# GELU with its bias from PSUM, and the expert's weights copied by VectorE, in a routed expert layer

## The chip, the cores and the metric

One of the cores of a Trainium2 chip runs the whole program. The metric is the device time of one execution in microseconds (us); the time of the kernel before is the median of three runs.

## What is computed

The reference is one transformer layer on x of shape (4, 1024, 128), all in f32: an adaptive layer norm and a gated linear attention with 16 heads, then a second adaptive norm and a layer of 8 experts of which each of the 4096 tokens uses two. The change touches only the experts. Cut to what matters:

```
h   = layernorm(x) * (1 + cb) + sb              # 4096 rows of 128
w   = softmax(h @ Wg + bg); top 2 of 8 experts, weights normalised
for e in range(8):                               # W1[e] 128x512, W2[e] 512x128
    y_e = gelu(h @ W1[e] + b1[e]) @ W2[e] + b2[e]
out = sum over the two chosen experts of weight * y_e
x   = x + gb * layernorm(out) * gamma + beta ...
```

The kernel computes an expert only for the rows that chose it.

## The kernel before

The attention part writes each token's normalised row twice into a DRAM tensor, `sorted_rows`, at a place that its expert and its rank give, so that rows of one expert lie together. VectorE then works out, for each of NB = 72 blocks of 128 rows, which expert it belongs to (`ebi`) and where it starts (`rbi`). The experts' first weights, both biases and W1 lie in SBUF in one table, `wtab`, with EW = 644 columns an expert: 512 of W1, 4 of b1 (one column for each group of 128 hidden units), 128 of b2. W2 lies in `w2s`.

The expert stage is a loop over the 72 blocks, unrolled by four, with each engine's order written out by hand and semaphores between them. For block i:

- SyncE (`load_rows`, L351) reads the block's start and loads 128 rows into buffer `xg[i % 4]`. It waits until block i-4 has been transposed (`Tx_done`) and its index written (`index_read`).
- TensorE (`pe_block`) transposes the rows of block i (`turn_rows`, L853), multiplies W1 with the rows of block i-1 into a PSUM bank `ps[2 + m]` (`hidden`, L861, four products of 128x128, each two matmul instructions in f32), and multiplies the GELU of block i-2 with W2 (`result`, L870).
- ScalarE copies the expert's 644 columns from `wtab` into `w1e[i % 4]` (`take_expert`, L565; L559 reads the expert's number into a register first) and does the GELU of block i-1 in one instruction of 512 columns, from `h1` in SBUF (`gelu`, L570).
- VectorE (`dve_block`) takes the transposed rows of block i out of PSUM (`take_rows`, L1295), adds b1 to the hidden values of block i-1, from PSUM into `h1` (`bias1`, L1300), writes the index by which block i-2 is scattered (`write_index`, L1288 and L1290), and adds b2 to the result of block i-2 (`bias2`, L1305).
- GpSimd scatters the result of each block by an indirect DMA into `y_rows` (L1491), and in the first 32 blocks, after every fourth, adds beta to one slice of x (`add_beta`, L1483, 128x512).

Other lines that are spoken of: L452 (ScalarE copies four pieces of 128 columns from PSUM with a per-partition scale), L1018 (a VectorE copy within SBUF, 512 columns). After the loop the two results of each token are gathered, combined, normalised and stored; nothing of that is changed.

The index of a block goes out of the same buffer as its rows:

```
def load_rows(i, m):
    row = sp.value_load(rbi[...i...], ...)
    wait(sp, S("Tx_done"), i - 3)
    wait(sp, S("index_read"), i - 3)
    sp.dma_start(xg[m], sorted_rows[bass.ds(row, P), :]).then_inc(S(f"rows_in{m}"), 16)
```

Of the kernel before, what the change touches and what calls it, by code (L numbers as in the profile page):

```python
# [23 lines left out]
I32 = mybir.dt.int32  # L24
U32 = mybir.dt.uint32
ALU = mybir.AluOpType
# [4 lines left out]
P = 128  # L31
# [33 lines left out]
def wait(eng, sem, value):  # L65

    if not (isinstance(value, int) and value <= 0):
        eng.wait_ge(sem, value)


def build(nc, x, wq_t, wk_t, wkv_t, wfu_t, wg2_spread, lnw, wo_t, wg, bg, w1, b1_t, w2, b2, gamma, beta, c_t, wmod,
          consts, out):
    ctx = ExitStack()
    with ctx:
# [137 lines left out]
        def temp(j, like):  # L212
# [22 lines left out]
            total_done eb_ready other_ready index_read rows_in0  # L235
            rows_in1 rows_in2 rows_in3 w1e_ready Tx_done xT_ready mm1_done h1_ready gelu_ready mm2_done y_ready gb_ready centred row_sums
            pair_ready square_ready varC stdC rstdC scaledC beta_added wog_ready""".split()
        s = {n: sem(n) for n in names}

        def S(n):  # L240
            return s[n]
# [127 lines left out]
        def _(act):  # L369
# [187 lines left out]

            def expert(i):
                return act.value_load(ebi[0:1, i:i + 1].bitcast(I32) if isinstance(i, int) else ebi[0:1, bass.ds(i, 1)].bitcast(I32), min_val=0, max_val=E - 1)  # L559

            def take_expert(i, m):

                e = expert(i)
                wait(act, S("y_ready"), i - 3)
                nc.scalar.activation(w1e[m], wtab[:, bass.ds(e * EW, EW)], ACT.Copy).then_inc(S("w1e_ready"), 1)  # L565

            def gelu(i, m):
                act.wait_ge(S("h1_ready"), i + 1)
                wait(act, S("mm2_done"), i - 1)
                nc.scalar.activation(ge[m], h1[m], ACT.Gelu).then_inc(S("gelu_ready"), 1)  # L570

            take_expert(0, 0)
            take_expert(1, 1)
            gelu(0, 0)
            for i in range(2, 4):
                take_expert(i, i)
                gelu(i - 1, (i - 1) % 2)
            with act.Fori(1, NB // 4) as j:
                for m in range(4):
                    take_expert(j * 4 + m, m)  # L580
                    gelu(j * 4 + m - 1, (m - 1) % 2)
            gelu(NB - 1, 1)

# [25 lines left out]
        def _(pe):  # L609
# [245 lines left out]
            def hidden(i, m, m4):  # L855

                pe.wait_ge(S("w1e_ready"), i + 1)
                pe.wait_ge(S("xT_ready"), i + 1)
                wait(pe, S("h1_ready"), i - 1)
                for c in range(FC):  # L860
                    last = nc.tensor.matmul(ps[2 + m][:, c * P:(c + 1) * P], w1e[m4][:, c * P:(c + 1) * P], xTe[m], start=True, stop=True)  # L861
                last.then_inc(S("mm1_done"), 1)
# [31 lines left out]
        def _(dve):  # L894
# [401 lines left out]

            def bias1(i, m, m4):
                dve.wait_ge(S("mm1_done"), i + 1)
                wait(dve, S("gelu_ready"), i - 1)
                V.tensor_tensor(h1[m].rearrange("p (c t) -> p c t", c=FC), ps[2 + m][:, :].rearrange("p (c t) -> p c t", c=FC),  # L1300
                                w1e[m4][:, F:F + FC].unsqueeze(2).to_broadcast([P, FC, P]), ALU.add).then_inc(S("h1_ready"), 1)

# [4 lines left out]
            def dve_block(i, j, m):  # L1307

                take_rows(i, m % 2)
                bias1(i - 1, (m - 1) % 2, (m - 1) % 4)  # L1310
                write_index(i - 2, j - (m < 2), (m - 2) % 4)
                bias2(i - 2, (m - 2) % 4)

            take_rows(0, 0)
            take_rows(1, 1)
            bias1(0, 0, 0)
            for i in range(2, 4):
                dve_block(i, 0, i)
            gate_weights()
            with dve.Fori(1, NB // 4) as j:  # L1320
                for m in range(4):
                    dve_block(j * 4 + m, j, m)
            bias1(NB - 1, 1, 3)
            for i in range(NB - 2, NB):
# [228 lines left out]
```

## Time and profile before

| What | Value |
|---|---|
| Median of 3 runs | 460.42 us (459.33 to 461.85) |
| The profiled execution | 461.38 us, span of its instructions 459.4 us |
| TensorE matmuls busy | 314.5 us, 68% |
| VectorE busy | 348.6 us, 76% |
| ScalarE busy | 231.7 us, 50% |
| GpSimd busy | 232.3 us, 51% |
| HBM traffic | 38.4 MB, 84 GB/s over the span |

The profile is one execution. Its span runs from the first to the last instruction; the device time has a little around it. The engines are PE (TensorE matmuls), PEld (its weight loads), DVE (VectorE), ACT (ScalarE), POOL (GpSimd) and SP (SyncE); a name with a q behind it, as DVEq, is the engine's instruction queue, where register work and semaphore waits are done. L1300 is line 1300 of the kernel. A group of instructions gives its busy time and the mean of one in ns, then how long its engine stood idle just before them and what ended that. In the chain of waits each step is what the next one waited for, and "issue" is time in which an engine waited for nothing that the profile shows. A matmul's end is modelled.

### The profile page before, as it was taken

To read this page: it belongs to the slowest core of one execution; us is meant where nothing else is said; L and a number is where in the kernel's file an instruction comes from. 1 tells how busy PE (TensorE), PEld (TensorE's weight loads), DVE (VectorE), ACT (ScalarE), POOL (GpSimd) and SP (SyncE) were. 2 spreads that over 40 slices of the span, in tenths; PEclk is the share of its full clock that TensorE was granted. 3 is DMA by queue.
4 is the path that set the end of the run, shared out by engine and by line. 5 is a ranking of instruction groups with operands and counts; after the bars stand their busy time and mean duration, and the time that the engine had idled before them with its cause. 6 is when DMAs were issued, how large, how long until landed. Compare 5 with 4: busy or idle time off the path is not lost.

```text
span 459.4 us, 16261 instructions
## 1 busy us (share of the span) xinstructions
PE 314.5 (68%) x5548; PEld 255.9 (56%) x5549; DVE 348.6 (76%) x1108; ACT 231.7 (50%) x479; POOL 232.3 (51%) x218
## 2 busy tenths in 40 slices
PE   0898987657667587586305888888889988984000
PEld 0555645445454455464204788788788888884000
DVE  4499789999999999986597666666656665653497
ACT  1275684465564546633204555555556565652441
POOL 2139730247887878877871554555544444443000
PEclk9999997577585655756555999999999999998555
DMA  7901600213318344700121121121111212110944
GB/s 203 184 1 37 160 14 26 70 45 91 118 43 225 112 116 135 252 27 27 49 83 34 54 57 52 48 58 50 52 53 55 58 52 58 55 58 20 317 114 103
DMA packets 42499, 38.62 MB, mean 84 GB/s; under 512 B 9789, under 2 KB 35904, under 8 KB 42448
## 3 DMA queue, kind: packets, MB, share of 16 engines
q1 hardware_dynamic: 32464, 25.28, 21.2%
q0 software_dynamic: 4352, 8.47, 5.7%
q10 hardware_dynamic: 5632, 4.17, 3.2%
q8 instruction: 35, 0.57, 0.5%
q14 instruction: 16, 0.13, 0.1%
HBM read 25.75 MB, written 12.67 MB: 84 GB/s over the span
## 4 chain that ended last, share of the span: by engine, by line
DMA 16%; PE 15%; DVE 12%; issue 11%; POOL 4%; SPq 1%; DVEq 1%; ACTq 0%; ACT 0%; POOLq 0%
DMA work<-sorted_rows 14%; PE ps L861 9%; POOL sorted_rows L1421 4%; PE ps L853 3%; DVE work L1290 2%; DVE work L1355 2%; DMA qk<-y_rows 2%; DVE work L1288 2%; DVE work L1337 1%; PE ps4x L870 1%; PE ps L719 1%; PE ps4x L731 1%; DVE work L1300 1%; DVE work L1043 1%; DVE xs L1358 1%
## 5 line engine op out<-in xcount | busy, mean ns | idle before, releaser
L1491 POOL DMA_INDIRECT y_rows<-work x72 | 70.9, 985 | 98.0 <-DVE work L1305 93.0
L1421 POOL DMA_INDIRECT sorted_rows<-h2x,pos x64 | 72.9, 1139 | 26.9 <-issue 16.8
L861 PE MATMUL ps<-work,gz 128*128 128x128 f32 x576 | 81.2, 285 | 0.2 <-issue 0.2
L1300 DVE TENSOR_TENSOR work<-ps,gz 128x512 f32<-128x512 f32 x72 | 49.7, 690 | 40.4 <-PE ps L861 40.4
L870 PE MATMUL ps4x<-kv,work 128*128 x576 | 77.3, 277 | 0.6 <-ACT work L570 0.6
L570 ACT ACTIVATE work<-work 128x512 f32<-128x512 f32 x72 | 45.4, 630 | 60.4 <-DVE work L1300 38.3
L861 PEld LDWEIGHTS ps<-work,gz 128*128 128x128 f32 x576 | 71.5, 195 | 2.5 <-issue 0.3
L870 PEld LDWEIGHTS ps4x<-kv,work 128*128 128x128 f32 x576 | 70.2, 192 | 1.0 <-issue 0.8
L565 ACT ACTIVATE gz<-qk 128x644 f32 x72 | 53.2, 740 | 16.0 <-issue 13.6
L853 PE MATMUL ps<-ct,work 128*128 128x128 f32 x72 | 22.1, 307 | 35.0 <-DMA work<-sorted_rows 35.0
L1028 DVE TENSOR_TENSOR_SCAN work<-work,diag 128x512 f32<-128x512 f32 x32 | 44.6, 1398 | 0.0
L1295 DVE COPY work<-ps 128x128 f32<-128x128 f32 x72 | 20.6, 286 | 19.8 <-PE ps L853 19.4
L853 PEld LDWEIGHTS ps<-ct,work 128*128 128x128 f32 x72 | 10.3, 143 | 42.0 <-issue 30.9
L719 PE MATMUL ps<-work 128*32 128x32 f32 x1024 | 17.5, 237 | 8.6 <-issue 8.5
L434 ACT ACTIVATE work<-work,ct 128x512 f32<-128x512 f32 x32 | 20.5, 711 | 3.8 <-DVE mod L1211 2.6
L1305 DVE TENSOR_TENSOR work<-ps4x,gz 128x128 f32<-128x128 f32 x72 | 20.5, 285 | 1.3 <-PE ps4x L870 1.2
L1043 DVE TENSOR_TENSOR work<-work,ps4x 128x512 f32<-128x512 f32 x32 | 21.4, 668 | 0.1
L421 ACT ACTIVATE work<-qk,ct 128x512 f32<-128x512 f32 x32 | 21.4, 724 | 0.0
L1405 POOL TENSOR_TENSOR work<-kv,work 128x256 f32<-128x256 f32 x16 | 11.8, 735 | 18.6 <-DVE work L1028 12.5
L719 PEld LDWEIGHTS ps<-work 128*32 128x32 f32 x1024 | 15.4, 149 | 10.3 <-issue 9.7
L452 ACT ACTIVATE work<-ps,ct 128x128 f32<-128x128 f32 x32 | 10.1, 480 | 20.7 <-PE ps L690 20.7
L707 PE MATMUL ps4x<-work,qk 32*32 32x128 f32 x1024 | 20.4, 362 | 0.0
(204 smaller groups left out, 637.8 us busy)
## 6 DMA issues: line engine op xcount, KB each, us to landing
work<-a_rows SPq DMA_DIRECT2D x64, 128.0 KB, 2.6
work<-sorted_rows SPq DMA_DIRECT2D x72, 65.0 KB, 1.8
qk<-in_w SPq DMA_DIRECT2D x1, 2048.0 KB
out_x<-xs SPq DMA_DIRECT2D x30, 64.0 KB, 1.8
y_rows<-work POOLq DMA_INDIRECT x72, 2.3
xs<-in_x SPq DMA_DIRECT2D x4, 256.0 KB, 8.5
sorted_rows<-h2x,pos POOLq DMA_INDIRECT x64
qk<-y_rows SPq DMA_DIRECT2D x2, 512.0 KB, 10.4
```

The lines of the kernel that those rows point to most:

```text
L421: last = nc.scalar.activation(Qx[m][:, h * W:(h + 1) * W], step_view(qT, n), ACT.Copy, scale=CA["head_of"][:, h:h + 1])
L565: nc.scalar.activation(w1e[m], wtab[:, bass.ds(e * EW, EW)], ACT.Copy).then_inc(S("w1e_ready"), 1)
L570: nc.scalar.activation(ge[m], h1[m], ACT.Gelu).then_inc(S("gelu_ready"), 1)
L719: last = nc.tensor.matmul(dst, ab[n % 2 * B + b][:, h * C:(h + 1) * C], v[:, :, (h % HG) * HD:(h % HG + 1) * HD], start=True, stop=True)
L853: nc.tensor.transpose(ps[m][:, 0:P], xg[m4][:, 0:P], ident).then_inc(S("Tx_done"), 1)
L861: last = nc.tensor.matmul(ps[2 + m][:, c * P:(c + 1) * P], w1e[m4][:, c * P:(c + 1) * P], xTe[m], start=True, stop=True)
L870: last = nc.tensor.matmul(ps[4 + m][:, 0:P], ge[m][:, c * P:(c + 1) * P], w2s[:, bass.ds(e * F + c * P, P)], start=(c == 0), stop=(c == FC ...
L1028: nc.vector.tensor_tensor_scan(ab[t % 8], ab[t % 8], diag[:, :], 0.0, ALU.mult, ALU.add).then_inc(S("E_ready"), 1)
L1043: nc.vector.tensor_tensor(e, e, rowbank[:, :, 0:P], ALU.mult).then_inc(S("P_ready"), 1)
L1300: V.tensor_tensor(h1[m].rearrange("p (c t) -> p c t", c=FC), ps[2 + m][:, :].rearrange("p (c t) -> p c t", c=FC), w1e[m4][:, F:F + FC].uns ...
L1421: nc.gpsimd.indirect_dma_start(sorted_rows, bass.IndirectOffsetOnAxis(ap=pos[q % 2][:, k * B + b:k * B + b + 1], axis=0), h2x[q % 2][:, b, ...
L1491: nc.gpsimd.indirect_dma_start(y_rows, bass.IndirectOffsetOnAxis(ap=idy[m].bitcast(I32), axis=0), ye[m], None, bounds_check=bound, oob_is_ ...
```

## The change

ScalarE no longer copies the weights and no longer reads `h1`. It does the GELU in four instructions of 128 columns, each of which reads PSUM and adds its column of b1 from `w1e` as the activation's per-partition bias. VectorE's `bias1` is gone; in its place in `dve_block`, between taking the rows and writing the index, stands `take_expert`, now VectorE's, with its register load, its waits and a copy of 644 columns. TensorE's `hidden` waits for the GELU of two blocks before instead of for `bias1`. The first two blocks' weights are copied by VectorE after it has taken the rows of both.

```diff
--- before.py
+++ after.py
@@ -233,7 +233,7 @@
             vp_ready h2a_ready h2_ready rows_out0 rows_out1 zeros_ready rows_zeroed end_ready top_ready index_ready code_ready hot_ready counted rank_done rank_picked rank_summed pos_ready bf_ready size_ready mod_ready w2_in y_stored0 y_stored1 y_stored2
             y_stored3 gam_in x3_ready out_stored route_step logits_shifted exp_ready
             total_done eb_ready other_ready index_read rows_in0
-            rows_in1 rows_in2 rows_in3 w1e_ready Tx_done xT_ready mm1_done h1_ready gelu_ready mm2_done y_ready gb_ready centred row_sums
+            rows_in1 rows_in2 rows_in3 w1e_ready Tx_done xT_ready mm1_done  gelu_ready mm2_done y_ready gb_ready centred row_sums
             pair_ready square_ready varC stdC rstdC scaledC beta_added wog_ready""".split()
         s = {n: sem(n) for n in names}
 
@@ -555,31 +555,22 @@
             act.wait_ge(S("w1_in"), 16 * 3)
             act.wait_ge(S("centred"), 1)
 
-            def expert(i):
-                return act.value_load(ebi[0:1, i:i + 1].bitcast(I32) if isinstance(i, int) else ebi[0:1, bass.ds(i, 1)].bitcast(I32), min_val=0, max_val=E - 1)
-
-            def take_expert(i, m):
-
-                e = expert(i)
-                wait(act, S("y_ready"), i - 3)
-                nc.scalar.activation(w1e[m], wtab[:, bass.ds(e * EW, EW)], ACT.Copy).then_inc(S("w1e_ready"), 1)
-
-            def gelu(i, m):
-                act.wait_ge(S("h1_ready"), i + 1)
+            def gelu(i, m, m4):
+
+                act.wait_ge(S("mm1_done"), i + 1)
+                act.wait_ge(S("w1e_ready"), i + 1)
                 wait(act, S("mm2_done"), i - 1)
-                nc.scalar.activation(ge[m], h1[m], ACT.Gelu).then_inc(S("gelu_ready"), 1)
-
-            take_expert(0, 0)
-            take_expert(1, 1)
-            gelu(0, 0)
+                for c in range(FC):
+                    last = nc.scalar.activation(ge[m][:, c * P:(c + 1) * P], ps[2 + m][:, c * P:(c + 1) * P], ACT.Gelu, bias=w1e[m4][:, F + c:F + c + 1])
+                last.then_inc(S("gelu_ready"), 1)
+
+            gelu(0, 0, 0)
             for i in range(2, 4):
-                take_expert(i, i)
-                gelu(i - 1, (i - 1) % 2)
+                gelu(i - 1, (i - 1) % 2, i - 1)
             with act.Fori(1, NB // 4) as j:
                 for m in range(4):
-                    take_expert(j * 4 + m, m)
-                    gelu(j * 4 + m - 1, (m - 1) % 2)
-            gelu(NB - 1, 1)
+                    gelu(j * 4 + m - 1, (m - 1) % 2, (m - 1) % 4)
+            gelu(NB - 1, 1, 3)
 
 
             def squares(n):
@@ -856,7 +847,7 @@
 
                 pe.wait_ge(S("w1e_ready"), i + 1)
                 pe.wait_ge(S("xT_ready"), i + 1)
-                wait(pe, S("h1_ready"), i - 1)
+                wait(pe, S("gelu_ready"), i - 1)
                 for c in range(FC):
                     last = nc.tensor.matmul(ps[2 + m][:, c * P:(c + 1) * P], w1e[m4][:, c * P:(c + 1) * P], xTe[m], start=True, stop=True)
                 last.then_inc(S("mm1_done"), 1)
@@ -1294,11 +1285,13 @@
                 wait(dve, S("mm1_done"), i - 1)
                 V.tensor_copy(xTe[m], ps[m][:, 0:P]).then_inc(S("xT_ready"), 1)
 
-            def bias1(i, m, m4):
-                dve.wait_ge(S("mm1_done"), i + 1)
-                wait(dve, S("gelu_ready"), i - 1)
-                V.tensor_tensor(h1[m].rearrange("p (c t) -> p c t", c=FC), ps[2 + m][:, :].rearrange("p (c t) -> p c t", c=FC),
-                                w1e[m4][:, F:F + FC].unsqueeze(2).to_broadcast([P, FC, P]), ALU.add).then_inc(S("h1_ready"), 1)
+            def take_expert(i, m4):
+
+                e = dve.value_load(ebi[0:1, i:i + 1].bitcast(I32) if isinstance(i, int) else ebi[0:1, bass.ds(i, 1)].bitcast(I32), min_val=0, max_val=E - 1)
+                wait(dve, S("gelu_ready"), i - 3)
+                wait(dve, S("mm1_done"), i - 3)
+                wait(dve, S("y_ready"), i - 3)
+                V.tensor_copy(w1e[m4], wtab[:, bass.ds(e * EW, EW)]).then_inc(S("w1e_ready"), 1)
 
             def bias2(i, m4):
                 dve.wait_ge(S("mm2_done"), i + 1)
@@ -1307,20 +1300,21 @@
             def dve_block(i, j, m):
 
                 take_rows(i, m % 2)
-                bias1(i - 1, (m - 1) % 2, (m - 1) % 4)
+                take_expert(i, m)
                 write_index(i - 2, j - (m < 2), (m - 2) % 4)
                 bias2(i - 2, (m - 2) % 4)
 
+            dve.wait_ge(S("eb_ready"), 1)
             take_rows(0, 0)
             take_rows(1, 1)
-            bias1(0, 0, 0)
+            take_expert(0, 0)
+            take_expert(1, 1)
             for i in range(2, 4):
                 dve_block(i, 0, i)
             gate_weights()
             with dve.Fori(1, NB // 4) as j:
                 for m in range(4):
                     dve_block(j * 4 + m, j, m)
-            bias1(NB - 1, 1, 3)
             for i in range(NB - 2, NB):
                 write_index(i, NB // 4 - 1, i % 4)
                 bias2(i, i % 4)
```

## Rows read from the trace of the kernel before

**Rows 1.** Two windows: us; PE, PEld, DVE, ACT, POOL busy; PEclk; DMA

```profile
269.12:328.17 59.05, 50.26 (x409) 47.24 (x409) 38.37 (x121) 33.18 (x49) 31.51 (x30) 1.00 0.19 52
337.92:411.58 73.66, 66.80 (x544) 62.83 (x545) 45.69 (x160) 43.86 (x65) 31.44 (x32) 1.00 0.20 55
```

**Rows 2.** The page's groups of instructions: VectorE L1300 and ScalarE L570

```profile
L1300 DVE TENSOR_TENSOR work<-ps,gz 128x512 f32<-128x512 f32 x72 | 49.7, 690 | 40.4 <-PE ps L861 40.4
...
L570 ACT ACTIVATE work<-work 128x512 f32<-128x512 f32 x72 | 45.4, 630 | 60.4 <-DVE work L1300 38.3
```

**Rows 3.** Chain of waits at blocks 66 to 70: start us, us, what

```profile
404.57 0.17 DVE work L1290
...
406.98 0.33 PE ps L853
...
408.49 0.08 DVE work L1300
...
408.61 0.02 DVEq L68
408.63 0.05 issue
...
409.33 0.17 DVE work L1290
...
411.58 0.33 PE ps L853
```

**Rows 4.** Chain of waits, the stage's other transposes that are counted from

```profile
269.12 0.33 PE ps L853
...
328.17 0.33 PE ps L853
...
337.92 0.33 PE ps L853
```

**Rows 5.** Timeline, the stage's early blocks, GpSimd and VectorE: start us, us, what

```profile
258.10 0.98 POOL L1491 DMA_INDIRECT y_rows<-work  x1 [1.75 <-DVE work L1305]
...
258.62 0.16 DVE L1290 SCALAR_TENSOR_TENSOR work<-work 128x1 int32<-128x1 f32 x1
...
271.05 1.32 POOL L1483 TENSOR_TENSOR xs<-xs,work 128x512 f32 x1
...
271.32 1.07 DVE L1290 SCALAR_TENSOR_TENSOR work<-work 128x1 int32<-128x1 f32 x1
```

**Rows 6.** Timeline, VectorE's L1295 behind the transpose at 411.58

```profile
411.95 0.29 DVE L1295 COPY work<-ps 128x128 f32<-128x128 f32 x1 [0.41 <-PE ps L853]
```

**Rows 7.** Timeline, ScalarE: the GELU and the copies behind it

```profile
374.12 0.63 ACT L570 ACTIVATE work<-work 128x512 f32<-128x512 f32 x1 [0.26 <-DVE work L1300]
374.84 0.74 ACT L565 ACTIVATE gz<-qk 128x644 f32 x1
...
379.80 0.74 ACT L565 ACTIVATE gz<-qk 128x644 f32 x1 [0.49 <-issue]
```

**Rows 8.** Queue instructions at L559, L565 (ScalarE) and L1288 (VectorE): ns min/median/max

```profile
L559 ACTq TENSOR_LOAD <-work x72: 273/280/402, 240.8 to 413.7; - x72
...
L565 ACTq FUSED_REGOPS  x72: 46/46/57, 241.4 to 414.4; - x72
...
L1288 DVEq FUSED_REGOPS  x68: 57/57/71, 256.2 to 414.9; - x68
```

**Rows 9.** Line L1018, a copy within SBUF on VectorE

```profile
L1018 DVE COPY diag<-ct x1: 410/410/410, 35.0 to 35.0; 128x512 f32<-128x512 f32 x1
```

**Rows 10.** Chain of waits, TensorE from 412.90 us, with no wait between

```profile
412.90 0.89 PE ps4x L870 x8
413.91 0.89 PE ps L861 x8
414.80 0.89 PE ps4x L870 x8
```

**Rows 11.** The page's groups of instructions: ScalarE L452

```profile
L452 ACT ACTIVATE work<-ps,ct 128x128 f32<-128x128 f32 x32 | 10.1, 480 | 20.7 <-PE ps L690 20.7
```

## The prediction

> **What bounds the kernel now.** I read the page first. Over the whole span VectorE is the busiest engine and ScalarE is half idle, but that is an average over stages. The stage that is changed, 72 blocks of 128 rows, runs from about 247 to 420 us. In two stretches of it TensorE is busy 50.3 of 59.1 us and 66.8 of 73.7 us at full granted clock, VectorE only 38.4 and 45.7 [rows 1]. No engine is full, so a wait sets the pace. The groups of instructions show who waits for what [rows 2]: VectorE's bias pass L1300 stands 40.4 us for TensorE, and the GELU L570 60.4 us for others, so ScalarE is nowhere near its limit.
>
> The chain of waits shows how the circle closes [rows 3]. A DMA lands rows, L853 transposes them (0.33 us), L861 multiplies, L1300 adds the bias, L1288 and L1290 write the scatter index, and only then does SyncE issue the load of a later block, since it reuses the buffer whose index columns have just been read. VectorE writes the index of block i-2 while it works on block i, and the load that this frees is that of block i+2: one turn covers two blocks. It is 4.60 us from 406.98 to 411.58. Over the stage, the transposes at 337.92 and 411.58 are 16 turns apart, again 4.60 each, 2.30 a block; those at 269.12 and 328.17 are 12 turns apart, 4.92 and 2.46 [rows 3, 4]. The earlier blocks are dearer because GpSimd's L1483, once behind every fourth scatter up to that of block 31, makes L1290 take up to 1.07 us where it otherwise takes 0.16 [rows 5]. That reaches to about block 36, so I count 36 blocks of either kind.
>
> **The change, part by part.** *VectorE's bias pass goes.* L1300 leaves VectorE (0.69 us, 72 times) and, what counts more, the index no longer stands behind the end of L861. The wait for the multiplication and the 0.69 drop out of the turn.
>
> *The copy of the weights comes in at the same place.* VectorE now does, per block: rows (L1295), read the expert's number, copy 644 columns, index, second bias. A new turn is made of five parts.
>
> (a) Start of L853 to start of L1295: 411.58 to 411.95 [rows 3, 6], 0.37.
>
> (b) Start of L1295 to start of the copy. ScalarE has the same pair today: L570 at 374.12 and its copy L565 at 374.84, 0.72 us [rows 7]. L570 lasts only 0.63, and the queue's own work behind its dispatch decides, of which the load of the number is 0.28 and the rest register work and gaps [rows 8]. On VectorE one register instruction takes 57 ns where it takes 46 on ScalarE [rows 8], and the copy waits for three semaphores where ScalarE's waits for one; an extra one is 0.02 us and the 0.05 behind it (at 408.61) [rows 3]. So (0.72 - 0.28) x 57/46 + 0.28 = 0.83, plus 2 x 0.07: 0.97. Bounds: 0.29, L1295's own time, if the read hides wholly behind it [rows 6], and 1.12, ScalarE's worst pair, at 379.80, where 0.49 of idle time follows the 0.63 [rows 7].
>
> (c) The copy. VectorE has none of this width in the trace. An f32 copy within SBUF takes 0.41 us for 512 columns [rows 9]; in proportion that is 0.52 for 644, a little less with a fixed part in it: 0.50. The upper bound is L1300's rate, 0.69 for 512 [rows 2], so 0.87. I take 0.50, the row being the same operation between the same memories.
>
> (d) End of the copy to the end of L1290. Today L1300 starts at 408.49 and so ends at 409.18, L1290 ends at 409.50 [rows 2, 3]: 0.32.
>
> (e) End of L1290 to the next L853: 404.74 to 406.98 and 409.50 to 411.58 [rows 3]; 2.16.
>
> Sum: 0.37 + 0.97 + 0.50 + 0.32 + 2.16 = 4.32 us, 2.16 a block, against 2.30 today.
>
> In (b) the load of the number is measured at 0.28 us [rows 8]. The Trainium skill (DMA: Bandwidth & Descriptors, Latency and other measured facts) gives such a load a floor of about 600 ns. By that the turn would be 4.64, no shorter than now; the row decides.
>
> *TensorE's floor.* From the transpose at 411.58 the next starts are 412.90 (L870), 413.91 (L861), 414.80 (L870), and the last is followed after 0.89: two blocks in 4.11, with a waiting transpose in front. Without that wait the first 1.32 would be 1.01 like the second, 3.80 in all [rows 3, 10]. I take 4.0, 2.0 a block. That is close under 4.32.
>
> *ScalarE* loses 72 copies of 0.74 and 72 GELUs of 0.63 and gains 288 of 128 columns. L452 is four activations in a row that read PSUM with one per-partition operand: 10.1 us busy for 8 such fours, 1.26 each, though one alone lasts 0.48 [rows 11]. So 1.26 a block instead of 1.37. Bounds: 0.63, one GELU in one piece, and 1.92, four of 0.48 without overlap. What hides it: after L861 TensorE does L870, L853 and the next L861, some 1.9 us [rows 10], before it needs this GELU. The old path was 0.69 + 0.63 and two hand-overs, the new one 1.26 and one. I cost it at nothing; if the cover went, its price would be the excess over 1.9.
>
> *The earlier blocks.* L1483 still holds GpSimd for 1.32 us once in four blocks, so it will meet L1290 or a copy. Bounds: 0 and 1.32; today it costs (2.46 - 2.30) x 4 = 0.64. I take 0.40, since the index is written earlier in the block: 0.10 a block.
>
> *Start.* An idle ScalarE had the weights of the first blocks ready before any row landed; L861 could follow block 1's transpose at once. Now VectorE copies them only after (a) and (b), so L861 starts 0.37 + 0.97 + 0.50 after that L853 instead of 0.33: 1.5 lost. *End.* From the last L861 to the last L870 four pieces replace L1300 and L570, 1.32 and a hand-over: 0.2 gained. *Queues.* SyncE's loads and GpSimd's scatters keep their order. Behind the waiting copy on VectorE stand the index, which is in the turn, and the second bias, whose PSUM bank TensorE needs only a turn later.
>
> Sum: 36 blocks x (2.30 - 2.16) = 5.0; 36 x (2.46 - 2.26) = 7.2; less 1.5; plus 0.2: 10.9 us gained. The profiled execution took 461.38 us around a span of 459.4, 0.96 above the median of the runs, 460.42. I take the gain from the median: 449.5.
>
> **The rivals.**
>
> *TensorE becomes the bound.* Where the number's read hides, so that (b) is under 0.65, VectorE's turn is below 4.0 and TensorE's rules: 36 x 0.30 + 36 x 0.46 - 1.5 + 0.2 = 26.1 gained, 434.3. For it: a queue can run ahead of its engine. Against it: ScalarE's did, and still needed 0.72. Chance 0.16.
>
> *The turn is as long as before.* The copy runs at L1300's rate, or (b) is well above its 0.97: 4.5 to 4.7 a turn, the total within 0.5% of 460.4. Against it stands rows 9; for it, that VectorE is not seen doing such a read anywhere in this trace. Chance 0.16.
>
> *Slower: the copy waits for GpSimd.* The two engines do block each other: L1290 took 1.07 us beside L1483 [rows 5]. The scatter L1491 lasts 0.98 us and sits near the copy in every block. If each copy waits 0.49 for it, a turn is 4.81: 36 x 0.105 + 36 x 0.045 + 1.3 = 6.7 lost, 467.1. The sign turns at 0.30 us of wait per copy. Against it: L1290 took its usual 0.16 at 258.62, inside an L1491 that ran from 258.10 to 259.08 [rows 5], so a scatter does not shut VectorE out throughout. The Trainium skill (SBUF — State Buffer, SBUF: two separate sides) calls the port pair shared by the two engines an exclusive lock, and an f32 copy within SBUF one of its takers. The trace agrees for L1483; for the scatter it is what this rival asks. Chance 0.16.
>
> *ScalarE's pieces are too long.* At 1.92 us plus a hand-over of 0.1 the GELU would be late by about 0.1 us a block, 7 us of the gain lost, 457. It needs four pieces without overlap, against L452. Chance 0.04.
>
> **How the numbers follow.** The forecast keeps 0.48; its own range, with 0.3 us either way in a turn, is 438 to 461. The range given reaches from the TensorE case at 434 over the forecast to the unchanged case, up to 462, and leaves out the slower one. About what a measurement of this kernel can tell from no change is 0.5%, 2.3 us. Faster: 0.48 + 0.16 + 0.04 = 0.68. Same: 0.16. Slower: 0.16.
>
> **What would show it.** Right: a VectorE copy 128x644 of 0.50 us that starts 0.9 to 1.0 after L1295; L1288 starting before L861 ends; turns of about 4.3 us in the later blocks; four GELUs in 1.26 us; L853 still waiting for its DMA. Wrong: a copy of 0.87 us, or one that ends with each scatter; L853 following L870 with no wait (TensorE's floor); L870 waiting for ScalarE; turns above 4.6 us.

## The result, and the profile after

The kernel after takes 467.71 us (median of 4 runs, 466.59 to 468.81), the kernel before 459.88 on the same chip (4 runs, 459.22 to 461.85): a ratio of 1.0164, 95% interval 1.0134 to 1.0193. It is slower, where the forecast was 449.5 and faster.

The transposes of the stage mark where the time went. T0 is the first, T4 that of block 4, and so on; a turn is two blocks. All in us, each from the profiled execution of its kernel.

| | before | after | difference |
|---|---|---|---|
| T0 to T4, the start | 8.49 | 13.07 | +4.58 |
| T4 to T10 | 14.66 | 16.13 | +1.47 |
| T10 to T34, a turn | 59.05, 4.92 | 62.65, 5.22 | +3.60 |
| T34 to T36 | 5.16 | 6.10 | +0.94 |
| T36 to T70, a turn | 78.25, 4.60 | 75.84, 4.46 | -2.41 |
| T0 to T71, the stage | 167.66 | 175.85 | +8.19 |

The spans are 459.4 and 466.9, 7.5 apart. T0 itself is 0.4 later, and from T71 to the end it is 44.73 instead of 45.74, 1.0 gained. So the later blocks gained half of what was forecast, the start lost three times as much, and the earlier blocks, forecast as the largest gain, lost.

Windows of the kernel after: the start, and the two stretches of [rows 1], from T10 to T34 and from T38 to T70 (columns as there):

```profile
246.00:256.00 10.00, 6.61 (x27) 5.77 (x28) 3.95 (x9) 3.46 (x9) 0.00 (x0) 0.50 0.11 27
275.57:338.22 62.65, 51.41 (x408) 47.05 (x409) 41.19 (x121) 27.40 (x97) 31.40 (x31) 1.00 0.18 49
348.79:420.16 71.37, 66.76 (x544) 62.53 (x544) 42.47 (x161) 36.60 (x129) 32.21 (x32) 1.00 0.21 57
```

In the earlier blocks TensorE is busy 82% (51.41 of 62.65), a little less than the 85% in [rows 1]; in the later ones 94%, where it was 91%. Its groups, and those that took the place of [rows 2]:

```profile
L564 ACT ACTIVATE work<-ps,gz 128x128 f32<-128x128 f32 x288 | 82.2, 369 | 91.3 <-PE ps L852 91.3
...
L852 PE MATMUL ps<-work,gz 128*128 128x128 f32 x576 | 83.2, 289 | 11.9 <-DVE gz L1294 11.9
...
L1294 DVE COPY gz<-qk 128x644 f32 x72 | 51.9, 720 | 46.3 <-PE ps L852 35.9
```

The product with W1 (L852) now waits 11.9 us for VectorE's copy (L1294), and the copy has a mean of 0.72 us, which is no copy's own length: by its line the median is 515 ns and the longest 2219 ns.

```profile
L1294 DVE COPY gz<-qk x72: 496/515/2219, 248.9 to 423.5; 128x644 f32 x72
```

The timeline of the kernel after at one of the long ones (start us, us, what):

```profile
328.12 0.29 DVE L1286 COPY work<-ps 128x128 f32<-128x128 f32 x1 [0.25 <-PE ps L844]
328.65 0.98 POOL L1485 DMA_INDIRECT y_rows<-work  x1 [0.91 <-DVE work L1298]
...
329.08 2.21 DVE L1294 COPY gz<-qk 128x644 f32 x1 [0.66 <-PE ps L852]
...
329.63 1.29 POOL L1477 TENSOR_TENSOR xs<-xs,work 128x512 f32 x1
...
331.21 0.20 DVE L1279 TENSOR_SCALAR work<-work 128x1 f32<-128x1 f32 x1
331.34 0.49 PE L852 MATMUL ps<-work,gz 128*128 128x128 f32 x2 [1.26 <-DVE gz L1294]
```

GpSimd adds beta (L1477, the L1483 of [rows 5]) right behind a scatter. The copy was recorded 0.55 us before the add, and ends 0.37 after the add's end. TensorE stands 1.26 us for it, and the index and the next load stand behind it too. All eight adds meet a copy like this: the copies last 2.04 to 2.22 us, begin 0.38 to 0.56 before the add's record and end 0.36 to 0.37 after it. There is one add in every second turn. Between T10 and T36 the turns with an add last 5.77 to 6.21 us and those without one 4.32 to 4.57; in the kernel before, 5.15 to 5.37 and 4.52 to 4.67.

### The profile page after: what moved, and what is told of

It reads as the page before. It is cut to its first block, busy times and chain, and to the rows that moved or that the text cites. A ratio compares the mean times of both kernels' runs of the same rounds, so it can differ in the third digit from the quotient of the medians.

```text
span 466.9 us, 16457 instructions
## 1 busy us (share of the span) xinstructions
PE 316.8 (68%) x5548; PEld 256.4 (55%) x5549; DVE 348.3 (75%) x1109; ACT 215.5 (46%) x622; POOL 232.9 (50%) x218
## 4 chain that ended last, share of the span: by engine, by line
DMA 15%; issue 14%; PE 13%; DVE 10%; POOL 4%; DVEq 4%; SPq 1%; ACT 1%; ACTq 0%; POOLq 0%
DMA work<-sorted_rows 13%; PE ps L852 4%; POOL sorted_rows L1415 4%; PE ps4x L861 3%; PE ps L844 3%; DVEq L1290 2%; DVE work L1349 2%; DMA qk<-y_rows 2%; DVE work L1331 1%; DVE work L1279 1%; DVE work L1281 1%; PE ps L710 1%; PE ps4x L722 1%; DVE work L1034 1%; DVE xs L1352 1%
## 5 line engine op out<-in xcount | busy, mean ns | idle before, releaser
L564 ACT ACTIVATE work<-ps,gz 128x128 f32<-128x128 f32 x288 | 82.2, 369 | 91.3 <-PE ps L852 91.3
L1485 POOL DMA_INDIRECT y_rows<-work x72 | 71.9, 998 | 104.8 <-DVE work L1298 101.6
L852 PE MATMUL ps<-work,gz 128*128 128x128 f32 x576 | 83.2, 289 | 11.9 <-DVE gz L1294 11.9
L1294 DVE COPY gz<-qk 128x644 f32 x72 | 51.9, 720 | 46.3 <-PE ps L852 35.9
L852 PEld LDWEIGHTS ps<-work,gz 128*128 128x128 f32 x576 | 72.3, 197 | 16.5 <-DVE gz L1294 14.1
L861 PE MATMUL ps4x<-kv,work 128*128 x576 | 77.6, 279 | 1.3 <-ACT work L564 1.3
L861 PEld LDWEIGHTS ps4x<-kv,work 128*128 128x128 f32 x576 | 71.5, 195 | 1.7 <-issue 1.7
L844 PE MATMUL ps<-ct,work 128*128 128x128 f32 x72 | 22.2, 309 | 26.8 <-DMA work<-sorted_rows 26.6
L844 PEld LDWEIGHTS ps<-ct,work 128*128 128x128 f32 x72 | 10.4, 144 | 33.6 <-issue 24.3
L710 PE MATMUL ps<-work 128*32 128x32 f32 x1024 | 16.9, 232 | 11.2 <-issue 11.1
L452 ACT ACTIVATE work<-ps,ct 128x128 f32<-128x128 f32 x32 | 10.2, 483 | 20.7 <-PE ps L681 20.7
L474 ACT ACTIVATE work<-xs,work 128x128 f32<-128x128 f32 x32 | 13.2, 482 | 14.1 <-DVE work L1095 8.8
```

The costliest lines, as they stand in the source:

```text
L564: last = nc.scalar.activation(ge[m][:, c * P:(c + 1) * P], ps[2 + m][:, c * P:(c + 1) * P], ACT.Gelu, bias=w1e[m4][:, F + c:F + c + 1])
L710: last = nc.tensor.matmul(dst, ab[n % 2 * B + b][:, h * C:(h + 1) * C], v[:, :, (h % HG) * HD:(h % HG + 1) * HD], start=True, stop=True)
L844: nc.tensor.transpose(ps[m][:, 0:P], xg[m4][:, 0:P], ident).then_inc(S("Tx_done"), 1)
L861: last = nc.tensor.matmul(ps[4 + m][:, 0:P], ge[m][:, c * P:(c + 1) * P], w2s[:, bass.ds(e * F + c * P, P)], start=(c == 0), stop=(c == FC ...
L1294: V.tensor_copy(w1e[m4], wtab[:, bass.ds(e * EW, EW)]).then_inc(S("w1e_ready"), 1)
L1485: nc.gpsimd.indirect_dma_start(y_rows, bass.IndirectOffsetOnAxis(ap=idy[m].bitcast(I32), axis=0), ye[m], None, bounds_check=bound, oob_is_ ...
```

## The experiments

Theory, after the first look: the adds of beta hold the copy far longer than they held L1290, and the start has lost its table load's cover. Rivals: the scatters hold the copies throughout (the slower rival of the prediction), or the read of the number is the cost. They ran in four groups, each with the kernel before on its own chip: 459.33, 459.60, 459.03 and 461.18 us.

**The adds of beta, cut to one column, in the kernel after and in the kernel before.** Both leave beta out of x but for one column in 128. Line 1477 (1483 before):

```diff
-nc.gpsimd.tensor_tensor(v, v, GB[1].unsqueeze(1).to_broadcast([P, B, P]), ALU.add)
+nc.gpsimd.tensor_tensor(v[:, :, 0:1], v[:, :, 0:1], GB[1][:, 0:1].unsqueeze(1).to_broadcast([P, B, 1]), ALU.add)
```

> The changed kernel with GpSimd's add of beta (L1477) cut to one column of 128, so beta is left out but for that column. Lock theory (each L1477 stops a weight copy for about 1.7 us, nine turns of it): no copy above 0.8 us, early turns as short as the late ones (4.46 us), total 5 to 6 us below the changed kernel, about 462. Scatter theory (the copy waits for the scatters): copies stay long in the early blocks and the time falls by under 1.5 us.

> The kernel before with the same cut of beta. Lock theory: L1290 never above 0.2 us, turns 4.60 throughout, 5 us or so below the kernel before, about 455: then beta alone explains only some 1 us of the change's loss and the rest is the start. Rival (the add of beta is expensive only where a copy meets it): it falls by under 2.5 us.

Measured: 453.12 us (ratio to before 0.9871, 0.982 to 0.9922) and 454.68 (0.9906, 0.9873 to 0.9939). From T4 to T71, so without the start, they take 150.18 and 154.65, where the full kernels take 162.78 and 159.18. So the adds cost 12.6 us in the kernel after and 4.5 in the one before, 1.6 and 0.6 each. The difference, 8.1, is as large as the 7.8 us by which the change is slower. The kernel after fell by 14.6 us where 5 to 6 had been expected: the price of an add was still put too low. With an add of 4 columns the turns are 4.44 in the earlier blocks as in the later ones, and the longest copy is 766 ns, 0.27 us more than the shortest:

```profile
L1294 DVE COPY gz<-qk x72: 495/498/766, 246.9 to 408.4; 128x644 f32 x72
```

The scatters are still there, 72 of them; none holds a copy for longer than that.

**The table load ahead, and ScalarE's copies of the first two blocks.** In the first, one GELU of four unused columns stands behind the Exp; in the second, ScalarE copies the weights of blocks 0 and 1 as it did before, and VectorE begins with block 2:

```diff
+nc.scalar.activation(csil[:, :], cs[:, :], ACT.Gelu)
```
```diff
+for i in range(2):
+    e0 = act.value_load(ebi[0:1, i:i + 1]...)
+    nc.scalar.activation(w1e[i], wtab[:, bass.ds(e0 * EW, EW)], ACT.Copy).then_inc(S("w1e_ready"), 1)
...
-            take_expert(0, 0)
-            take_expert(1, 1)
+            dve.wait_ge(S("w1e_ready"), 2)
```

> The changed kernel with one GELU of 4 columns, result unused, placed right behind the exponential, so that the GELU table is loaded there. Start theory (the table load of 1.28 us stands on the way to the first GELU): the transpose of block 3 comes 1.3 us earlier or more, since TensorE also idles less there, total 1.3 to 2.5 us below the changed kernel, about 465.8. Rival (the first product of W2 is late for another reason, as TensorE's lower clock): under 0.5 us.

> The changed kernel, but ScalarE copies the weights of blocks 0 and 1, as in the kernel before; VectorE copies from block 2 on. Start theory (weights 2 us later, table load in the way, TensorE's clock low for longer): from the transpose of block 0 to that of block 4 about 8.5 us instead of 13.1, total 4 to 5 us below the changed kernel, about 463.3; more than the 4 us that the early table alone gave. Rival (the stage catches up later, as its turns are set by VectorE): under 2 us.

Measured: 463.93 us (1.0097, 1.0065 to 1.0128) and 461.69 (1.0049, 1.0026 to 1.0072), so 3.8 and 6.0 under the change (3.1 and 5.3 by the ratios, as each ran on a chip of its own), both more than expected. T0 to T4 takes 9.91 and 8.19, against 13.07 after and 8.49 before. The timeline of the kernel after shows two losses:

```profile
247.37 0.48 PE L844 MATMUL ps<-ct,work 128*128 128x128 f32 x1 [0.56 <-DMA work<-sorted_rows]
...
248.92 0.50 DVE L1294 COPY gz<-qk 128x644 f32 x1 [0.74 <-issue]
249.47 2.08 PE L852 MATMUL ps<-work,gz 128*128 128x128 f32 x8 [1.62 <-DVE gz L1294]
...
251.73 1.28 ACT L564 ACT_TABLE_LOAD   x1 [8.98 <-PE ps L852]
...
254.31 2.07 PE L861 MATMUL ps4x<-kv,work 128*128 x8 [0.84 <-ACT work L564]
```

L852 starts 2.10 us behind the transpose; before it was 0.33. That is the 1.5 that was forecast, at 1.8. The rest is the table load for the GELU. It is placed with the first GELU and so behind that GELU's waits; 1.28 us of it now lie between the first L852 and the first GELU. In the kernel before, the same load was issued with L570 too, yet ran early, while nobody waited:

```profile
243.63 1.28 ACT L570 ACT_TABLE_LOAD   x1
```

TensorE stands meanwhile, and its granted clock over 246 to 256 us is 0.50, its lower level of 1.2 GHz, where the kernel before had 0.73 with 9.17 us busy instead of 6.61. L861 takes 2.07 us and begins 7.94 behind T0; in the second experiment it begins 5.15 behind T0 and lasts 1.11:

```profile
249.84 1.11 PE L864 MATMUL ps4x<-kv,work 128*128 x8
```

Turn by turn, the first takes 4.97 us after and 3.20 before: 1.8 lost, and the kernel with the early table has the same 4.97. The second takes 8.10 after, 4.94 with the early table, 5.28 before. Not all of this 8.10 belongs to the change. Seven of the other kernels here start just like it. In three of them the second turn takes 7.54 to 8.03 us, with a granted clock of 0.50 or 0.51 over 246 to 256 us. In the four others it takes 6.10 or 6.11, and three of these, those without adds at the start, have a clock of 0.69 to 0.78 there. So the late table costs 1.2 us (6.10 against 4.94), and the other 2.0 go with a clock that rose late in some executions; no run shows why. T0 to T4 lies between 10.9 and 13.1 us in these kernels, so one profile each fixes the start to no better than 2 us.

**Half the change each.** From the kernel before, one takes only the four GELU pieces from PSUM and drops L1300 (ScalarE goes on copying), the other only moves the copy to VectorE (L1300 stays, behind it).

```diff
 take_expert(j * 4 + m, m)
-gelu(j * 4 + m - 1, (m - 1) % 2)
+gelu(j * 4 + m - 1, (m - 1) % 2, ((m - 1) % 4) // 2)
...
 take_rows(i, m % 2)
-bias1(i - 1, (m - 1) % 2, (m - 1) % 4)
 write_index(i - 2, j - (m < 2), (m - 2) % 4)
```
```diff
 take_rows(i, m % 2)
+take_expert(i, m)
 bias1(i - 1, (m - 1) % 2, (m - 1) % 4)
```

> From the kernel before, only the GELU part of the change: four GELUs from PSUM with bias, VectorE's L1300 gone, while ScalarE still copies the weights. ScalarE's block is then four GELUs (the last is dispatched 0.77 after the first), 0.73 to read the number, 0.74 of copy: about 2.3 us a block, so ScalarE bounds it. Theory (each half of the change carries its own costs, the copy on VectorE the bad ones): no loss at the start, beta costs less than before since VectorE writes the index while it would wait: 2.3 us a block all through, about 457. Rival (the late table load and the PSUM reads are bad by themselves): 462 or above.

> From the kernel before, only the copy part of the change: VectorE copies the weights between its rows and the bias pass, which stays. Theory: the turn is the new one plus L1300's 0.6, so 4.9 to 5.0 in the late blocks, every L1483 that meets a copy costs 1.7 us, and the first product comes 2 us later: about 480. Rival (the copy hides in VectorE's wait for L861, since it does not lengthen the way over L1300): turns of 4.6, and only start and beta cost, about 468.

Measured: 443.9 us (0.965, 0.9622 to 0.9678) and 482.6 (1.048, 1.0442 to 1.0519), 15.7 under and 23.0 over the kernel before. The first beats both kernels, and the 457 expected of it: that sum had put the read of the number one after the other with the GELUs. Its turns are 4.26 early and 4.24 late, its T0 to T4 8.11. Windows of its two stretches, and two of its groups (L565 is ScalarE's copy, L1303 the second bias):

```profile
268.14:319.22 51.08, 49.35 (x411) 46.80 (x409) 22.79 (x96) 43.16 (x121) 31.56 (x31) 1.00 0.21 61
323.62:395.73 72.11, 69.84 (x578) 66.27 (x579) 28.38 (x136) 60.69 (x170) 33.36 (x35) 1.00 0.21 60
```
```profile
L1303 DVE TENSOR_TENSOR work<-ps4x,gz 128x128 f32<-128x128 f32 x72 | 21.0, 292 | 78.9 <-PE ps4x L874 78.9
...
L565 ACT ACTIVATE gz<-qk 128x644 f32 x72 | 54.0, 751 | 1.1
```

TensorE is busy 97% in both. ScalarE does copy and GELUs, 84% busy (60.69 of 72.11), and keeps up: its copy has 1.1 us of idle time ahead of it in all 72 blocks, as the number is read while the GELUs before it still run. VectorE, at 45% and 39%, waits for TensorE, and the adds cost next to nothing (4.26 against 4.24). The chain of waits is TensorE alone (L857 transpose, L865 and L874 the products):

```profile
357.65 0.33 PE ps L857
357.97 1.05 PE ps L865 x8
359.03 0.89 PE ps4x L874 x8
359.92 0.11 PE ps L857
...
361.81 0.21 PE ps L857
...
365.86 0.30 issue
366.17 0.33 PE ps L857
```

Four blocks take 366.17 - 357.65 = 8.52 us, 4.26 a turn, with 0.30 of "issue" at the end of the unrolled loop.

In the other half a late turn takes 5.20. Its chain of waits over all the later blocks, by line (L1290 is the bias pass there, L1285 takes the rows, L1295 reads the number):

```profile
by line: issue 25.5%; DVE work L1290 23.0%; DVEq L1295 11.3%; DMA work<-sorted_rows 8.1%; DVE work L1285 6.2%; PE ps L851 4.6%; DVE work L1278 4.3%; DVEq L68 3.8%; DVE work L1303 2.5%; DVE work L1280 2.4%; DVE gz L1299 2.2%; DVEq L1278 2.0%
```

TensorE's product and the DMA have 12.7% of it together, most of the rest is VectorE's: rows, read, copy, bias pass and index stand one behind the other on one engine. The two halves give -15.7 and +23.0, in sum +7.3, and the whole change +7.8. That they add so well is luck. From T4 to T36 the halves give -10.0 and +8.9, in sum -1.0, and the whole +6.0; from T36 to T70 they give -6.1 and +10.2, in sum +4.1, and the whole -2.4. Two differences of some 7 us cancel.

**All adds ahead of the scatters, in the kernel after and in the kernel before.**

```diff
-with pool.Fori(0, NT) as j:
-    for m in range(4):
-        scatter(j * 4 + m, m)
+for j in range(NT):
     add_beta(j)
-with pool.Fori(NT, NB // 4) as j:
+with pool.Fori(0, NB // 4) as j:
```

> The changed kernel with all eight adds of beta moved ahead of GpSimd's scatters, nothing left out. Lock theory: no long copy inside the stage; GpSimd is idle there for some 14 us, so the 10.4 us of adds cost only where they meet VectorE's centring or the first copies, up to 3 us. About 456. Rival (the gain of the cut of beta came from less work or from elsewhere): 463 or above.

> The kernel before with the same move of the adds. Lock theory: L1290 at 0.16 throughout, turns of 4.60, 2 to 5 us below the kernel before, about 456: level with the changed kernel after the same move, so that what is left of the change is about zero. Rival (the change is good by itself and only beta spoils it): this one at least 3 us above the changed kernel with the same move.

Measured: 455.77 us (0.992, 0.9892 to 0.9947) and 455.25 (0.9901, 0.9867 to 0.9934). Turns are 4.47 and 4.45 after, 4.58 and 4.59 before. Both times are as expected. With the same work and no collision in the loop, the change is worth nothing: from T4 on it gains 4.3 us, and to T4 it loses 2.6 in these two profiles. The adds now lie in the start, and in the kernel after four of the first copies meet them there and last 1.00 to 1.56 us.

**The phase of the adds.** Four edits leave the copy at 644 columns and change where the add meets it. The first two change the way to the copy as well, and the third the adds themselves; only the fourth moves the adds and nothing else. The first reads the expert's number ahead of taking the rows:

```diff
+e = read_expert(i)
 take_rows(i, m % 2)
-take_expert(i, m)
+take_expert(i, m, e)
```

The second reads the next block's number ahead of the second bias, in three blocks of four:

```diff
 write_index(i - 2, j - (m < 2), (m - 2) % 4)
+e = read_expert(i + 1) if nxt else None
 bias2(i - 2, (m - 2) % 4)
```

The third cuts each add into four of 128 columns, one behind each of the first 32 scatters, and the fourth makes the add wait until a later block's index has been read:

```diff
+v = step_view(xs, n)[:, m * P:(m + 1) * P]
+ins = nc.gpsimd.tensor_tensor(v, v, GB[1], ALU.add)
...
     scatter(j * 4 + m, m)
-add_beta(j)
+    add_beta(j, m)
```
```diff
+pool.wait_ge(S("index_read"), j * 4 + 5)
 add_beta(j)
```

> The changed kernel with the read of the expert's number placed ahead of the take of the rows in each block of VectorE's loop, so that it runs while VectorE waits for the transpose. My step (b): the copy then starts 0.35 to 0.5 us after L1286 instead of 0.91 to 1.12, late turns fall from 4.46 to TensorE's floor of 4.1, total 5 to 8 us below the changed kernel, about 461. Rival (the queue does not run ahead and the read costs the same wherever it stands, or the late turns are bound by something else): same within 1.5 us.

> The changed kernel with the read of the next block's expert number placed ahead of the second bias of the block, where VectorE waits for TensorE anyway (for three blocks of four; the loop's first reads where it did). Step (b): L1286 to the copy falls from 0.9 to 1.1 us to about 0.25 in these blocks, with L1286 not delayed as in e4. Late turns towards the 4.25 us that e5 shows with the copy on ScalarE; the early copies miss most of L1477. About 457. Rival (the late turns of 4.46 are bound by something other than the read): late turns unchanged, and only the collisions change.

> The changed kernel with each add of beta cut into four of 128 columns, one behind each of the first 32 scatters; nothing left out. Lock theory, price by length (a copy waits until the add has ended): adds of 0.4 us, a copy waits up to 0.9 us in each of 32 blocks or misses them: between 455 and 468. Rival (it is the length of the add that shuts the copy out while the scatter still runs; with 4 columns in e1 nothing was shut out): copies stay under 0.8 us, turns of 4.5 from the start, about 456.

> The changed kernel with one wait more on GpSimd: each add of beta starts once VectorE has written the index of the first block of the next four, so right behind a copy and its index. Phase theory: the copy before it keeps its 0.50 us, the next one is touched by 0.3 us at most, early turns 4.5, total 8 to 12 us below the changed kernel, about 457. Rival (an add costs the same wherever it falls): copies or L1281 still stretched by over 1 us, total above 463.

| | us | ratio, interval | early turn | late turn | copies beside an add |
|---|---|---|---|---|---|
| first | 459.36 | 1.000, 0.9973 to 1.0027 | 4.82 | 4.36 | 0.50 |
| second | 452.27 | 0.9857, 0.9806 to 0.9908 | 4.37 | 4.41 | 1.34 to 1.47 |
| third | 456.62 | 0.9931, 0.9900 to 0.9962 | 4.55 | 4.43 | 0.55 to 0.90 |
| fourth | 455.54 | 0.9896, 0.9845 to 0.9948 | 4.52 | 4.48 | 0.55 to 0.84 |

In the first, the copy is 0.93 us ahead of the add and gets away; L1281 (the index) takes its place, held to the add's end (330.93 + 1.61 = 332.54, the add ends at 332.51):

```profile
330.28 0.50 DVE L1297 COPY gz<-qk 128x644 f32 x1
...
330.93 1.61 DVE L1281 SCALAR_TENSOR_TENSOR work<-work 128x1 int32<-128x1 f32 x1
331.21 1.30 POOL L1481 TENSOR_TENSOR xs<-xs,work 128x512 f32 x1
```

In the second, the copy follows the rows at once and begins within the add. It is again held to 0.36 us after the add's end, but it starts earlier in its turn, and the early turns are no longer than the late ones. Neither kernel reached the late turns expected of it (4.1 and about 4.25):

```profile
291.01 0.28 DVE L1286 COPY work<-ps 128x128 f32<-128x128 f32 x1
291.03 1.30 POOL L1484 TENSOR_TENSOR xs<-xs,work 128x512 f32 x1
291.22 1.47 DVE L1297 COPY gz<-qk 128x644 f32 x1
```

In the fourth, the same 512-column add runs between two copies; the next one meets at most its tail:

```profile
299.68 1.27 POOL L1477 TENSOR_TENSOR xs<-xs,work 128x512 f32 x1 [0.82 <-DVE work L1281]
300.51 0.79 DVE L1294 COPY gz<-qk 128x644 f32 x1 [0.62 <-PE ps L852]
```

Eight waits on GpSimd, which remove no work, are worth 467.71 - 455.54 = 12.2 us between runs on different chips (the kernel before took 459.88 beside one and 461.18 beside the other), and 11.2 of them from T4 to T71 (151.60 against 162.78), where the start plays no part. So it is the phase of the add that costs, not its work. In the third, 15 of the 32 short adds (0.46 to 0.48 us alone) meet a copy that begins 0.25 to 0.60 ahead. These copies are not held to the add's end: all of them end 0.30 after the add's start, and the add itself then takes 0.60 to 0.62.

**All together.** The adds first, ScalarE's two copies and the early read (one kernel), and the waits in place of the adds first (another):

> The changed kernel with everything that was found against it mended at once: ScalarE copies the first two blocks' weights, the adds of beta stand ahead of the scatters, and the numbers are read early. If start, lock and read are the whole price of the copy on VectorE, this comes to e5's time: 444 to 447. Rival (VectorE as the place of the copy has a price beyond them): 449 or above.

> e13 together with ScalarE's copies of the first two blocks' weights (e9) and the early reads (e10). If start, lock and read are the whole price of the copy on VectorE: about 447, turns of 4.3. Rival (the late turns of 4.41 that e10 showed stay, against 4.24 in e5): 449 to 452, 5 us or more above e5, and then what is left is the way through VectorE once in four blocks, where the read still stands before the copy.

Measured: 451.23 us (0.981, 0.9747 to 0.9872) and 449.94 (0.9757, 0.9711 to 0.9803). The hope for less fell: late turns stay at 4.44 and 4.45. In the second of them the chain of waits still goes through VectorE once in four blocks, where the number is read behind the rows, and the adds meet the copies again (1.29 to 1.39 us), the wait having been over by then. Both are slower than the half change at 443.9, by 6.0 and 7.3 us on other chips (5 and 7 by the ratios): the copy on VectorE has a price beyond what these edits mend.

## Why the prediction was wrong, step by step

**The earlier blocks: the step that failed.** The prediction took 0.40 us per add and bounded it by 0 and 1.32, the add's own length, from the L1290 of [rows 5]. Measured: 1.6 per add. The bound was the wrong one: what an add cost a copy here is the time from the copy's start to the add's end and then 0.36 more, 2.2 us instead of 0.50, on the path in every one of eight cases. Before, a short L1290 met the add, after part of it was over. Over T4 to T36, 32 blocks, the forecast was 32 x 0.20 = 6.4 gained and the result 6.0 lost, 12.4 apart. Without the adds the kernel after takes 72.67 there instead of 84.89, so the adds cost 12.2, and 9.0 more than 8 x 0.40. The rest is that its turns without an add are 4.54 long and not 4.32. The prediction said that an add "will meet L1290 or a copy", but it priced both by what L1290 pays, and no rival had a copy that waits for an add.

**The start.** 1.5 forecast, 4.6 measured in this profile. The copy behind the rows was near (1.8). The table load was not in the sum, though it stood ahead of L570 in the trace; it cost 1.2. Neither was the clock that TensorE is granted there, which rose late in this execution and makes up another 2.0.

**The later turns.** 4.32 forecast, 4.46 measured, a gain of 0.14 instead of 0.28. The chain of waits of the kernel after shows both kinds of turn, one by VectorE and one by TensorE alone:

```profile
397.85 0.34 PE ps L844
...
398.30 0.08 DVE work L1286
...
398.41 0.31 DVEq L1290
...
399.33 0.08 DVE gz L1294
...
399.89 0.21 DVE work L1279
...
400.12 0.17 DVE work L1281
...
400.51 1.80 DMA work<-sorted_rows
...
402.35 0.33 PE ps L844
402.68 0.99 PE ps L852 x8
403.67 0.89 PE ps4x L861 x8
404.56 0.11 PE ps L844
404.67 0.89 PE ps L852 x8
405.57 0.89 PE ps4x L861 x8
406.46 0.30 issue
406.76 0.34 PE ps L844
```

The first is 4.50 long. (a) is 0.45 instead of 0.37; (b), 398.30 to 399.33, 1.03 instead of 0.97; (c) and (d), from the copy's start to the index's end at 400.29, 0.96 instead of 0.82; (e) 2.06 instead of 2.16. Each term is within 0.14, and their sum is 0.18 over the forecast. The second, 4.41, is no wait of VectorE's: it is TensorE's own work with 0.30 of "issue" at the loop's end. The floor was taken at 4.0 and is 4.26, as the half change shows; the 0.30 once in four blocks was not in [rows 10]. Reading the number early cuts (b) to 0.21 in three blocks of four and yet takes only 0.05 off the turn. The turn whose length VectorE sets begins with the loop's first block, and that is the one block that still reads behind its rows (1.03 to 1.04). The chain of waits of that kernel shows it; the turn is 4.53, and the next is TensorE's own again, 4.41:

```profile
380.81 0.34 PE ps L844
...
381.38 0.31 DVEq L1289
...
382.29 0.08 DVE gz L1297
...
385.34 0.33 PE ps L844
```

**Right.** The copy's 0.50 where no add meets it; (b), 0.86 to 1.04 in the later blocks; the four GELUs, 1.14 for 1.26, waited for only once, at the start (0.84); L844 still waiting for its DMA, 11.0 us over the stage. The load of the number in (b) is 0.31 us in the chain above, so the row decided rightly against the floor of about 600 ns that the Trainium skill gives (DMA: Bandwidth & Descriptors, Latency and other measured facts). The end gained 1.0, not 0.2. One sum does not come out: turns of 4.5 to 4.7 were put within 0.5% of 460.4, but by the forecast's own way of adding up 4.5 is 4.5 us faster, 1.0%.

**The slower rival** named 467.1, and 467.71 was measured. That is luck, as its mechanism is not what happened: it wanted 0.49 us of every copy for a scatter. In the later blocks copies beside scatters last 0.50 to 0.78 us and the turns are shorter than before. A scatter with no add behind it does hold a copy, but only one that begins 0.52 to 0.80 us behind the scatter's start; it then ends 1.30 behind that start, so it loses 0.28 at most. Two GpSimd instructions stand in that place, and the prediction let the wrong one be the rival. The Trainium skill (SBUF — State Buffer, SBUF: two separate sides) calls the pair of ports an exclusive lock for the instruction. The copies that begin within an add agree, held until 0.35 to 0.37 us after it. It also says that whichever of the two starts first keeps the pair; the copies of the kernel after, recorded up to 0.56 us ahead of the add, were held all the same, and here the measurement decides.

**Open.** Why a copy recorded ahead of the add is held. Its start lies in the scatter that runs just before the add, 0.42 to 0.60 us behind the scatter's start. Where no add stands behind the scatter, a copy that begins 0.45 to 0.51 behind that start takes its 0.50, and the scatter grows from 0.98 to as much as 1.12. With the 512-column add behind it, a copy that begins at the same point is held for 2.2. With the 128-column add it takes 0.84 to 0.90, with the 4-column add 0.50. One that begins 0.06 behind the scatter's start, 0.92 ahead of the add, takes 0.50 too (one of the eight adds where ScalarE copies the first two weights). So the add behind the scatter decides although its own record has not begun. The Trainium skill (Perfetto Trace Analysis, GPSIMD Engine Instruction) calls the recorded span of a GpSimd instruction unreliable and its start that of its read; no run here shows when the add takes the port. An add behind an empty stretch, with a copy begun at a chosen time before it, wasn't tried.

## What to carry to other kernels

Price a collision of two engines by the one that waits, not by how long the other lasts: here from the copy's start to the end of the 512-column add and 0.36 us more, while a 128-column add held it for less. Look at the phase in which the new instruction will meet the old one. Judge a change of two parts by each part alone, and by stages: here one half is worth 15.7 us and the other costs 23.0. That other half moved work from an engine with cover for its register reads to one that stands on the path. When work is taken from an engine, look at what rode along with it unseen, as the table load did.

## What was not expected of the hardware

- A 0.50 us copy within SBUF on VectorE took 2.04 to 2.22 us beside a 1.30 us add on GpSimd whose record begins 0.38 to 0.56 us after the copy's.
- Eight adds of the same size cost 1.6 us each in the kernel after and next to nothing once eight waits had moved them in the turn.
- A copy that begins 0.42 to 0.48 us into a scatter took 0.50 us with nothing behind the scatter and 2.2 with a 512-column add behind it, whose record had not begun.
- ScalarE's table load (1.28 us) ran at 243.63 us where ScalarE had a copy ahead of its first GELU, and at 251.73, behind the GELU's waits, where it had none.
- TensorE loses 0.28 to 0.30 us at the end of each pass through its loop when nothing else holds it.
- Kernels that start alike had a granted TensorE clock of 0.50 to 0.51 over 246 to 256 us in some executions and 0.69 to 0.78 in others, worth 2 us.
- A read of a number into a register on VectorE lasts 0.31 us, but 0.86 to 1.04 us go by from the start of the instruction before it to the start of the one that uses it.
